# Graph convolution and feed-forward layer on one core: the register row of chunk columns in groups of eight, the reach of the bounds on VectorE

**Profiler page.** One profiled execution on the slowest core, in us unless ns is written; L12 is line 12 of the kernel. 1 busy time (PEld: TensorE's weight loads), 2 busy tenths in 40 slices (PEclk: granted clock), 3 DMA queues, 4 the chain that ended last, 5 costly groups with the idle time before them and its releaser, 6 DMA issues.

```text
span 808.5 us, 11007 instructions
## 1 busy us (share of the span) xinstructions
PE 727.6 (90%) x4182; PEld 407.3 (50%) x4182; DVE 314.6 (39%) x705; ACT 307.6 (38%) x605; POOL 110.8 (14%) x152
## 2 busy tenths in 40 slices
PE   3566666799979999999999999999899999989997
PEld 2455455455534555555644444445355568434443
DVE  6465333323446201133421011002877667953222
ACT  5445444336645757547542124312034335200000
POOL 4228734000000000000000000000910010300000
PEclk9555555699989999999999999999999999999999
DMA  5300000215344231204201013102421022011111
GB/s 183 137 3 2 3 4 1 81 41 157 100 137 131 79 105 56 94 18 140 97 14 28 15 53 109 61 1 78 177 66 63 1 89 79 1 53 52 53 53 46
DMA packets 20269, 53.75 MB, mean 66 GB/s; under 512 B 4151, under 2 KB 6967, under 8 KB 20208
## 3 DMA queue, kind: packets, MB, share of 16 engines
q1 hardware_dynamic: 18256, 46.40, 18.1%
q0 software_dynamic: 1952, 6.49, 2.1%
HBM read 47.52 MB, written 5.12 MB: 65 GB/s over the span
## 4 chain that ended last, share of the span: by engine, by line
PE 69%; DVE 10%; ACT 9%; DMA 5%; issue 4%; SPq 1%; POOL 0%; ACTq 0%; DVEq 0%
PE psum L1675 19%; PE psum L1652 18%; PE psum L1765 10%; PE psum L1703 8%; PE psum L1528 5%; DMA stage<-in_W 4%; PE psum L1488 3%; ACT arena L1188 3%; PE psum L1449 2%; DVE arena L839 2%; ACT junk L1252 2%; ACT arena L1137 2%; DVE arena L991 1%; ACT arena L1249 1%; DMA arena<-arena 1%
## 5 line engine op out<-in xcount | busy, mean ns | idle before, releaser
L1652 PE MATMUL psum<-arena 128*128 128x417 f16 (+3 forms) x864 | 154.6, 340 | 1.9 <-DVE arena L860 1.9
L1675 PE MATMUL psum<-arena 128*128 128x512 f16 (+1 forms) x720 | 155.9, 379 | 0.0
L1652 PEld LDWEIGHTS psum<-arena 128*128 128x128 f16 (+1 forms) x864 | 85.9, 100 | 69.9 <-DVE arena L860 2.7
L1675 PEld LDWEIGHTS psum<-arena 128*128 128x128 f16 (+1 forms) x720 | 72.2, 100 | 82.7
L1765 PE MATMUL psum<-arena 128*128 128x512 f16 (+1 forms) x480 | 106.8, 383 | 0.6 <-DVE arena L1008 0.6
L1449 PE MATMUL psum<-adj,arena 128*128 128x417 f16 (+3 forms) x480 | 90.9, 350 | 4.9 <-DVE val L854 4.6
L1703 PE MATMUL psum<-arena,adj 128*128 128x512 f16 (+3 forms) x400 | 87.8, 379 | 0.0
L1528 PE MATMUL psum<-arena 128*128 128x130 f16 x313 | 49.8, 291 | 40.4 <-ACT arena L1188 30.3
L1765 PEld LDWEIGHTS psum<-arena 128*128 128x128 f16 (+1 forms) x480 | 48.5, 101 | 57.1 <-issue 2.3
L1449 PEld LDWEIGHTS psum<-adj,arena 128*128 128x128 f16 (+1 forms) x480 | 47.4, 100 | 45.7 <-DVE val L854 5.0
L595 POOL TENSOR_TENSOR arena<-arena,row_bc 128x1024 f32<-128x1024 f32 (+1 forms) x10 | 23.1, 2344 | 301.6 <-DMA arena<-in_x 301.6
(11 more groups left out here) (247 smaller groups left out, 696.3 us busy)
## 6 DMA issues: line engine op xcount, KB each, us to landing
stage<-in_W SPq DMA_DIRECT2D x32, 384.0 KB, 3.1
stage<-in_W SPq DMA_DIRECT2D x22, 512.0 KB, 3.4
arena<-in_x SPq DMA_DIRECT2D x18, 512.0 KB, 7.2
stage<-in_WT SPq DMA_DIRECT2D x12, 512.0 KB, 3.6
out<-arena POOLq DMA_DIRECT2D x9, 512.0 KB, 2.9
stage<-in_WpdT SPq DMA_DIRECT2D x16, 135.5 KB, 2.1
adj<-in_WT SPq DMA_DIRECT2D x4, 512.0 KB, 4.1
arena<-arena SPq DMA_DIRECT2D x60, 4.0 KB, 1.8
```

The lines of the kernel that those rows point to most:

```text
L1652: ins = T.matmul(bank[3 * (mt % 2) + j][0:m, 0:n], w1_slot[mt][:, wp, k, 0:m], t1T[tp][:, k, n0:n0 + n], start=(k == 0 and q == 0), stop=( ...
L1675: ins = T.matmul(bank[2 * (t % 3) + j][0:m, :], hT[hp][0:K, k, t * P:t * P + m], w2_slot[k][0:K, wp, j * 512:(j + 1) * 512], start=(k == 0 ...
```

**Starting point.**

| | before |
|---|---|
| time, median of 3 | 809.7 us (808.83 to 812.1) |
| the profiled execution's own time | 810.3 us |
| its span | 808.5 us |
| TensorE busy | 727.6 us (90%) |
| VectorE, ScalarE, GpSimd busy | 314.6, 307.6, 110.8 us |
| TensorE busy in 29 to 100 us, granted clock | 47.38 of 71 us, 0.55 |
| TensorE busy in 178 to 808 us, granted clock | 610.34 of 630 us, 0.99 |

**Task.**

```python
# x (1250, 1024) f32; src, dst (40000,) int32, sorted by dst; dst = int(1250 * u**2)
def gcn_conv(x, W, b):
    h = x @ W
    norm = inv_sqrt_deg[src] * inv_sqrt_deg[dst]
    return segment_sum(h[src] * norm[:, None], dst) + b      # src, dst with self loops added

x = x + gcn_conv(relu(gcn_conv(layernorm(x), W1, b1)), W2, b2)   # 1024 -> 1500 -> 1024
y = layernorm(x)
x = x + y @ W.T + routed_low_rank(y)        # top 1 of 4 experts of ranks 1, 2, 4, 8
```

**Patch.**

`place_row` gets eight places for each group of seven chunks, begins at a multiple of 16 bytes, and the eighth place is set to zero. Every read into registers then takes eight values that begin at a multiple of 32 bytes from the row's start; before it took seven (five in the first group), one group right behind the other, from a start that was not a multiple of 16 bytes. The operations on three columns that work out the bounds move from GpSimd to VectorE, ahead of its first operation on the indices; the power of -1/2 and the product behind it become a square root on ScalarE.

```diff
--- before.py
+++ after.py
@@ -59,6 +59,7 @@
 T1_SCALE = 8.0
 
 KG = 7
+KROW = 8
 KRING = 4 * KG
 SRING = 7 * KG
 SLOTS = MT + 1
@@ -222,7 +223,8 @@
         keys = c.take(2 * CROWS).rearrange("p (h j e) -> p h j e", h=2, j=CG)
         slot_key = c.take(NG * KG * 2).rearrange("p (s two) -> p s two", two=2)
         key_iota = c.take(KEYS)
-        place_row = c.take(NG * KG, I32)
+        c.at = -(-c.at // 8) * 8
+        place_row = c.take(NG * KROW, I32).rearrange("p (g i) -> p g i", i=KROW)
         key_col = c.take(CROWS, F32)
         src_col = c.take(CROWS, F32)
         c = Carve(arena4, A4)
@@ -487,6 +489,9 @@
 
         @block.gpsimd
         def _(gp):
+            gp.wait_ge(S_["cleared"], 1)
+            gp.iota(number, [[P, CG]], base=1, channel_multiplier=1, allow_small_or_imprecise_dtypes=True)\
+                .then_inc(S_["numbered"], 1)
             gp.memset(big16[:], 0.0).then_inc(S_["consts_z"], 1)
             gp.memset(ident[:], 0.0).then_inc(S_["consts_z"], 1)
             gp.memset(minus16[:], 0.0).then_inc(S_["consts_z"], 1)
@@ -496,26 +501,6 @@
                                  pattern=[[-1, P]], channel_multiplier=1).then_inc(S_["consts"], 1)
             for o, v in ((ones16[:], 1.0), (ones[:], 1.0), (place16[:], 0.0)):
                 gp.memset(o, v).then_inc(S_["consts"], 1)
-            gp.wait_ge(S_["cleared"], 1)
-            rlink = Link(gp, "link_r")
-            rlink(gp.iota(number, [[P, CG]], base=1, channel_multiplier=1, allow_small_or_imprecise_dtypes=True))
-            rlink(gp.tensor_scalar(part, number, P / E, 1.0, ALU.mult, ALU.min))
-            rlink(gp.tensor_scalar(reach, part, -1.0, 1.0, ALU.mult, ALU.add))
-            rlink(gp.tensor_tensor(reach, reach, part, ALU.mult))
-            rlink(gp.tensor_scalar(reach, reach, 1e-6, None, ALU.max))
-            gp.wait_ge(S_["cleared"], 5)
-            rlink(gp.tensor_tensor(low_end, reach, minus_half[:, 0, 0:CG], ALU.pow))
-            rlink(gp.tensor_tensor(reach, reach, low_end, ALU.mult))
-            rlink(gp.tensor_scalar(reach, reach, REACH, REACH_0, ALU.mult, ALU.add))
-            rlink(gp.tensor_tensor(low_end, part, reach, ALU.subtract))
-            rlink(gp.tensor_tensor(high_end, part, reach, ALU.add))
-            rlink(gp.tensor_scalar(low_end, low_end, 0.0, None, ALU.max))
-            rlink(gp.tensor_tensor(low_end, low_end, low_end, ALU.mult))
-            rlink(gp.tensor_tensor(high_end, high_end, high_end, ALU.mult))
-            rlink(gp.tensor_scalar(low_end, low_end, float(N), -BELOW, ALU.mult, ALU.add))
-            rlink(gp.tensor_scalar(high_end, high_end, float(N), ABOVE, ALU.mult, ALU.add))
-            rlink(gp.tensor_scalar(number, number, NCH + 0.5, None, ALU.is_lt))
-            gp.tensor_tensor(low_end, low_end, number, ALU.mult).then_inc(S_["reach_made"], 1)
             gp.iota(key_iota, [[1, KEYS]], base=0, channel_multiplier=0,
                     allow_small_or_imprecise_dtypes=True).then_inc(S_["iota_made"], 1)
             for o, pattern in ((win_key[:], [[KEYS, NWIN]]),):
@@ -636,9 +621,25 @@
             V.memset(pair_one, ONE_PAIR).then_inc(S_["cleared"], 1)
             for o, v in ((eps_c, 1e-5), (minus_half, -0.5), (xsq, 1.0)):
                 V.memset(o, v).then_inc(S_["cleared"], 1)
-            for o in (small[:], gate[:]):
+            for o in (small[:], gate[:], place_row[0:1, :, KG:KROW]):
                 V.memset(o, 0.0).then_inc(S_["cleared"], 1)
 
+            dve.wait_ge(S_["numbered"], 1)
+            link(V.tensor_scalar(part, number, P / E, 1.0, ALU.mult, ALU.min))
+            link(V.tensor_scalar(reach, part, -1.0, 1.0, ALU.mult, ALU.add))
+            link(V.tensor_tensor(reach, reach, part, ALU.mult))
+            V.tensor_scalar(reach, reach, 1e-6, None, ALU.max).then_inc(S_["spread_made"], 1)
+            dve.wait_ge(S_["spread_root"], 1)
+            link(V.tensor_scalar(reach, reach, REACH, REACH_0, ALU.mult, ALU.add))
+            link(V.tensor_tensor(low_end, part, reach, ALU.subtract))
+            V.tensor_tensor(high_end, part, reach, ALU.add)
+            link(V.tensor_scalar(low_end, low_end, 0.0, None, ALU.max))
+            link(V.tensor_tensor(low_end, low_end, low_end, ALU.mult))
+            V.tensor_tensor(high_end, high_end, high_end, ALU.mult)
+            link(V.tensor_scalar(low_end, low_end, float(N), -BELOW, ALU.mult, ALU.add))
+            V.tensor_scalar(high_end, high_end, float(N), ABOVE, ALU.mult, ALU.add)
+            link(V.tensor_scalar(number, number, NCH + 0.5, None, ALU.is_lt))
+            V.tensor_tensor(low_end, low_end, number, ALU.mult).then_inc(S_["reach_made"], 1)
 
             dve.wait_ge(S_["dst_in"], 16)
             link(V.scalar_tensor_tensor(max_i, dst_i, float(NWIN * W), dst_i, ALU.is_lt, ALU.mult))
@@ -1164,6 +1165,8 @@
 
             act.wait_ge(S_["cleared"], 5)
             A(warm, eps_c, ACT.Sqrt)
+            act.wait_ge(S_["spread_made"], 1)
+            A(reach, reach, ACT.Sqrt).then_inc(S_["spread_root"], 1)
             words = feat_words.bitcast(F32)
             A(words, pair_one.to_broadcast([P, FBUFS * FSLOT * P // 2]), ACT.Copy).then_inc(S_["feat_ones"], 1)
 
@@ -1172,7 +1175,8 @@
             A(feat[:, :, 2, :], low_i, ACT.Copy).then_inc(S_["feat_made_a"], 1)
 
             act.wait_ge(S_["places_turned"], 1)
-            A(place_row[0:1, :], bank[5][0:1, 0:NG * KG], ACT.Copy, scale=2.0).then_inc(S_["places_made"], 1)
+            A(place_row[0:1, :, 0:KG], bank[5][0:1, 0:NG * KG].rearrange("p (g i) -> p g i", i=KG), ACT.Copy, scale=2.0)\
+                .then_inc(S_["places_made"], 1)
 
             act.wait_ge(S_["flag_set"], 1)
             bad = act.value_load(flag_i[0:1, 0:1], min_val=0, max_val=P)
@@ -1407,7 +1411,7 @@
             T = nc.tensor
 
             pe.wait_ge(S_["consts"], NCONST - 1)
-            pe.wait_ge(S_["cleared"], 7)
+            pe.wait_ge(S_["cleared"], 8)
             pe.wait_ge(S_["ends_made"], 1)
             T.matmul(bank[6][:, 0:2 * CG], next_row, ends16[:], start=True, stop=False, skip_group_check=True)
             T.matmul(bank[6][:, 0:2 * CG].rearrange("p (k j) -> p k j", k=2)[:, :, 0:CG - 1], corner,
@@ -1468,7 +1472,7 @@
             pe.wait_ge(S_["flag_set"], 1)
             bad = pe.value_load(flag_i[0:1, 0:1], min_val=0, max_val=P)
             with pe.If(bad == 0):
-                place = [[pe.alloc_register(f"place{h}_{i}") for i in range(KG)] for h in range(2)]
+                place = [[pe.alloc_register(f"place{h}_{i}") for i in range(KROW)] for h in range(2)]
 
                 def scores(st):
 
@@ -1508,7 +1512,7 @@
                 for st in range(AHEAD):
                     scores(st)
                 pe.wait_ge(S_["places_made"], 1)
-                pe.load(place[0][0:NCH - KG * (NG - 1)], place_row[0:1, KG * (NG - 1):NCH])
+                pe.load(place[0], place_row[0:1, NG - 1, :])
                 for st in range(NG):
                     g = NG - 1 - st
                     n = min(KG, NCH - KG * g)
@@ -1517,7 +1521,7 @@
                     at = [pe.snap(r, min_val=512 * WBANK, max_val=512 * (WBANK + WBANKS - 1) + NT * (SUP - 1))
                           for r in place[st % 2][0:n]]
                     if g:
-                        pe.load(place[(st + 1) % 2], place_row[0:1, KG * (g - 1):KG * g])
+                        pe.load(place[(st + 1) % 2], place_row[0:1, g - 1, :])
                     pe.wait_ge(S_["src_made"], st + 1)
                     pe.wait_ge(S_["key_made"], st + 1)
                     for i in range(n - 1, -1, -1):
```

**After the run.** Change in run time: -3.9%.

| | before | after |
|---|---|---|
| time, median of 4 | 810.29 us (808.83 to 812.1) | 779.57 us (777.52 to 779.68) |
| ratio, 95% interval | | 0.9614 (0.9588 to 0.964) |
| span of the profiled execution | 808.5 us | 777.8 us |
| last read into registers begins | 146.8 us | 116.1 us |
| from there to the end | 661.7 us | 661.7 us |

What follows compares the result with a forecast made beforehand. The prediction took TensorE's read into registers to bound each edge-stage step. A gain between 30 and 16 us over 40 reads, nearer 30, less 1.7 us at the start, gave 784 us, range 775 to 796 us.

Steps and rivals of the forecast that it cites:

- The price of a read: Edge stage, TensorE's register reads: 0.22 us an access plus 0.14 us fixed; two full aligned lines cost 0.59 us.
- The prediction's strongest rival: Edge-stage reads: each register read alone wherever it lies, eight cost 1.92 us, kernel 827 us; chance of slower 0.04.
- That a read counts in full on the path: Edge stage: the read stands between a group's score products and main products, so it bounds a step.
- TensorE's own products: Edge-stage steps: with reads of 0.59 us these products bind at about 2.25 us a step, for 30 us won.
- The lower bound of the gain: Edge stage, if an aligned read only reaches 1.06 us: 40 x (3.01 - 2.6) = 16 us won.
- The cost at the start: Ahead of the first work on the indices: 14 small VectorE operations and a ScalarE root delay feature rows by 1.7 us.
- That what follows passes the gain on: After the edge stage: what follows is released by TensorE's last products, so the gain should pass on.

**Why the prediction was right, and where its terms were off.**

**What sets the time.** The kernel went from 810.29 to 779.57 us because TensorE's sequencer reads a group's columns from SBUF into registers in 0.59 us instead of 1.70 us (one in four: 1.06 us). It does so once in each of the 45 steps of the edge stage, in which the adjacency matrix is built from the edges, and the main products of a step start 0.26 us after the read ends. That the read is the cause is shown by two kernels that differ from the changed one in nothing else. With the row four bytes off its 16-byte line a read took 1.94 us and the kernel 827.04 us; with seven of the eight aligned values read, 1.06 us and 792.26 us. The new row alone, with the bounds left where they were, took 777.37 us; the bounds alone moved, with the old row, 812.57 us for 809.66.

**The price of a read was right.** The prediction took from two old reads (five values in 1.25 us, seven in 1.70 us) 0.22 us for each access and 0.14 us fixed, and took a full, aligned line of four values as one access. That gives about 0.59 us for two lines, 1.03 for a line and three singles and 1.92 for eight singles; measured were 0.592, 1.057 and 1.935 us. An "access" is a way to count: the rows show how long a read takes, and not what the engine does within it. The prediction's strongest rival, that each register is read alone wherever it lies, names the right price for a misaligned row, and the kernel that it would give (827 us) is the one that four bytes of offset make; for the aligned row it fell. A rival named only for the experiments, that a read costs by the lines it touches, fell twice: it could tell neither 1.06 from 0.59 us for the same two lines, nor 1.94 us for three. The Trainium skill, in "Runtime: NRT & Kernel Launch", section "Instruction fetch mechanics", gives about 200 ns a register for loads into registers. The misaligned reads here, which come from SBUF, took 0.24 us a register (1.935 / 8), and the aligned ones 0.07 us (0.592 / 8): the measured times decide here, and they differ by alignment.

**That a read counts in full on the path was right, and more so than predicted.** Step and read go together in the kernels that were run (means over the 39 steps between the last 40 reads, in us; the old row's 1.54 us is the mean of short and long reads; the granted clock of TensorE is that of 31 to 71 us):

| kernel | read | step | step less read | clock |
|---|---|---|---|---|
| changed, row four bytes off | 1.94 | 3.40 | 1.47 | 1.00 |
| before | 1.54 | 3.01 | 1.47 | 0.54 |
| before, bounds moved | 1.54 | 3.01 | 1.47 | 0.74 |
| changed, seven values read | 1.06 | 2.53 | 1.47 | 0.63 |
| changed, six of GpSimd's operations later | 0.59 | 2.07 | 1.48 | 0.93 |
| changed, bounds left in place | 0.59 | 2.18 | 1.59 | 0.95 |
| changed | 0.59 | 2.18 | 1.59 | 0.88 |

Only the last two have more than 1.48 us beside their reads. The difference, 0.11 us in each of 39 steps or some 4 us, is what TensorE waits for GpSimd in them (twice, 4.3 us together).

**Two terms were mis-sized, and by luck they partly offset each other.** The first: the prediction took a step of 2.65 us at a read of 1.06 us, took off 0.4 us, and let TensorE's own products bind at 2.25 us. The step at 1.06 us is 2.53 us, and nothing binds above the read: without the waits for GpSimd the step falls by the full 0.47 us, to 2.07. (The lower bound of the gain, for reads of 1.06 us, was worked out with steps of 2.6 us, where the 2.65 us of its own row would give 14 us and not 16.) In the changed kernel the 39 steps took 85.1 us; 5.1 us of them are the excess of the two steps with a wait for GpSimd (from one step's score products to the next 4.25 and 4.97 us, against 2.05), and the rest makes 2.05 us a step. So the step was forecast 0.2 us too long, 8 us over 40 steps. The second: GpSimd was left out of the reckoning. It joins the windows that TensorE sums degrees from, in the same queue as operations of 2.3 us on feature rows; as the steps grew shorter it fell behind, and TensorE waited 1.87 and 2.41 us for it. From 29 to 100 us it had 38.77 us of work before and 50.32 us after, and after the change its timeline shows no wait from 53.67 to 88.78 us. With six of GpSimd's operations put twelve steps later both waits were gone and the kernel took 776.16 us beside 779.14 us.

**The cost at the start was right in size.** The prediction let 14 small operations and a root delay the feature rows by 1.7 us. They left at 8.58 us for 6.95, and the 40 reads began 1.6 us later. This delay does not vanish in later waits: the last transfer of feature rows that TensorE waits for ahead of these reads is issued at 21.12 us for 19.69 with the bounds left in place, and TensorE goes on at 30.83 us for 29.32. In medians the bounds' part cost 2.9 us alone (812.57 for 809.66) and about 2 us on top of the row (779.57 or 779.14 for 777.37); 1.4 to 1.6 us of it can be seen in the starts of the reads, the rest stays open.

**That what follows passes the gain on was right.** From the last read to the end it is 661.7 us before and 661.7 us after, and between 660.0 and 662.1 us in the five kernels made from them.

**The sum.** Steps 117.4 less 85.1 us, or 32.3 us won, less 1.6 us at the start: 30.7 us, the difference of the spans (808.5 less 777.8). The forecast of 784 us had 27.4 us won in the steps: 30 us by its own sum, taken down by 2.6 us toward the case that an aligned read only reaches 1.06 us. That caution makes more than half of the 4.4 us by which the kernel came out below the forecast. The two mis-sized terms together make 2.3 us, and the kernel before took 0.6 us more than the 809.7 us that the prediction started from, which takes off as much.

**What to carry to other kernels.**

A read of values into registers stands in the stream of its engine and counts as busy nowhere, and the profile can put the wait that it causes down to another engine (here ScalarE, for 29.1 us). Look for the read's own rows, and see whether the products start a fixed time after its end (here 0.26 us). Begin each group on a 16-byte line and read full fours, even if that reads a value that nobody wants: eight aligned values took 0.59 us, seven 1.06 us, eight from four bytes further on 1.94 us. When a step that repeats is shortened, count what every other engine has to do in one such step: the first whose queue no longer fits takes back a part of the gain. Count it by stretches: GpSimd had 50 us of work in 71 us on average and still fell behind, because its long operations stood close together.

**What the runs showed of the hardware.**

- A read of one value (the flag on the path) took 0.50 us, one of eight aligned values 0.59 us. The line through the other reads (0.14 us + 0.22 us for each access) would give 0.36 us for one, so it does not hold down to a single value. The Trainium skill, in "DMA: Bandwidth & Descriptors", section "Latency and other measured facts", has a floor of about 600 ns for a `tensor_load`; the aligned reads (0.592 us) agree with it, the read of one value lies 0.1 us under it.
- The granted clock of TensorE did not set these steps. From 31 to 71 us it was 0.54 before (nearly all at the lower of its two levels), 0.88 in the changed kernel and 1.00 (the higher level) with the row four bytes off, where the steps were the longest of all (132.7 us for 39, 3.40 us each). With the bounds alone moved it was 0.74, with the reads and the step of before. What a step takes beside its read was 1.47 us at 0.54 and at 1.00. The seven score products take 0.76 us at 63.36 us before and 0.44 us at 48.24 us after, but they run beside the read.
- Where a read begins decides, and not the full lines that it covers: of the 40 old reads of seven values, the 30 that by the kernel's own offsets began 4, 8 or 12 bytes behind a 16-byte line all took 1.70 or 1.71 us, and the 10 that began on one 1.06 us.
